# Last learned layer of a graph network: one unit less added on VectorE per quad, node features transposed once and copied twice

## Time and profile before

| | before |
|---|---|
| median of 3 runs | 13,915.83 us (13,912.0 to 13,923.61) |
| the profiled execution's own time, its span | 13,926.05 us, 13,924.0 us |
| busy over the whole span: TensorE, VectorE, ScalarE, GpSimd | 41%, 37%, 16%, 57% |
| busy in 11,800 to 12,300 us: TensorE, VectorE, ScalarE, GpSimd | 448.39, 462.19, 279.52, 379.05 us |
| TensorE's granted clock in that stretch | 0.97 |

### The profile page before, as it was taken

How to read it: one execution, slowest core, us unless ns; L and a number is a source line. 1 busy time by engine, 2 the same in 40 slices (tenths; PEclk the granted TensorE clock), 3 DMA queues, 4 the chain that set the end, 5 groups by cost and what they waited for, 6 DMA issues and landing times. The chain is left out here.

```text
span 13924.0 us, 192692 instructions
## 1 busy us (share of the span) xinstructions
PE 5776.9 (41%) x81726; PEld 5122.3 (37%) x81726; DVE 5168.7 (37%) x5503; ACT 2181.5 (16%) x3067; POOL 7934.8 (57%) x7346
## 2 busy tenths in 40 slices
PE   1000000000000289888988000000007889888679
PEld 0000000000000178787888000000006777777568
DVE  4545454000000711011101132322316989999711
ACT  0111110000000000000000121111104555555300
POOL 5777776777777230203020777777676777777230
PEclk6555555555555599989998555555558999999889
DMA  4545452000000079777976211111110111111169
GB/s 147 185 163 183 162 182 93 0 0 0 0 0 0 23 278 343 298 278 281 342 298 256 38 40 34 36 37 34 30 25 22 40 40 40 33 40 40 35 251 336
DMA packets 506692, 1622.27 MB, mean 117 GB/s; under 512 B 223736, under 2 KB 306032, under 8 KB 414768
## 3 DMA queue, kind: packets, MB, share of 16 engines
q1 hardware_dynamic: 252928, 1371.92, 26.6%
q0 software_dynamic: 234368, 154.18, 5.8%
q10 hardware_dynamic: 18608, 84.35, 1.5%
HBM read 1262.49 MB, written 352.41 MB: 116 GB/s over the span
## 5 line engine op out<-in xcount | busy, mean ns | idle before, releaser
L204 POOL DMA_INDIRECT z_l<-table,idx_l x1568 | 1913.2, 1220 | 686.8 <-issue 490.8
L889 POOL DMA_INDIRECT adj<-worth,sq x1568 | 1660.6, 1059 | 548.0 <-issue 511.9
L204 POOL DMA_INDIRECT g_l<-table_l,idx_l x1568 | 1658.3, 1058 | 524.8 <-issue 514.7
L204 POOL DMA_INDIRECT g_gat<-table,idx_gat x1568 | 1625.9, 1037 | 559.0 <-issue 540.4
L1996 PE MATMUL p_t<-prod,ident 128*128 128x192 f32 x9464 | 1782.4, 339 | 153.4 <-issue 91.1
L1996 PEld LDWEIGHTS p_t<-prod,ident 128*128 128x128 f32 x9464 | 1567.3, 195 | 224.7 <-issue 170.5
L1102 PE MATMUL p_cnt<-hi,lo 128*128 128x98 bf16 x1568 | 264.4, 262 | 2186.6 <-issue 1993.3
L1102 PEld LDWEIGHTS p_cnt<-hi,lo 128*128 128x128 bf16 x1568 | 143.0, 122 | 2308.0 <-issue 2103.3
L995 DVE TENSOR_TENSOR lo<-p_sv,lo_f 128x1792 bf16<-128x1792 f32 x112 | 226.1, 2019 | 1978.8 <-remote 1586.1
L1090 PE MATMUL p_h<-wd,emb_s 80*128 80x128 f32 x392 | 104.1, 444 | 2032.5 <-DMA emb_s<-in_emb_t 978.9
L1660 PE MATMUL pr<-diag,ones 128*128 128x256 f32 x2 | 1.2, 712 | 2233.7 <-DVE diag L1678 2233.7
(11 more groups left out here) (470 smaller groups left out, 11107.3 us busy)
## 6 DMA issues: line engine op xcount, KB each, us to landing
cells_cheb<-adj SPq DMA_DIRECT2D x560, 1344.0 KB
adj<-zeros SPq DMA_DIRECT2D x28, 7056.0 KB
cells_l<-adj SPq DMA_DIRECT2D x140, 1344.0 KB
cells_cheb<-adj SPq DMA_DIRECT2D x56, 672.0 KB
gat_rows<-prod_gat ACTq DMA_DIRECT2D x28, 952.0 KB
g_l<-table_l,idx_l POOLq DMA_INDIRECT x1568
start_rows<-zeros SPq DMA_DIRECT2D x28, 896.0 KB
scanned_rows<-msg_l ACTq DMA_DIRECT2D x28, 896.0 KB
```

Of the source, the lines that this page charges most:

```text
L204: return pool.indirect_dma_start(out=dest, out_offset=None, in_=table_ap, in_offset=bass.IndirectOffsetOnAxis(ap=index, axis=0))
L889: pool.indirect_dma_start(out=adj, out_offset=bass.IndirectOffsetOnAxis(ap=cell[:, t:t + 1], axis=0), in_=worth_u[:, t:t + 1], in_offset=N ...
```

```diff
-            ADDED = (7, 7, 3, 3, 4, 2, 3, 2, 2, 2, 3, 3, 7, 7)
+            ADDED = (6, 6, 2, 2, 3, 1, 2, 1, 1, 1, 2, 2, 6, 6)
...
-                p_zt, p_ht = p_z[:, 0:4 * P], p_z[0:64, 4 * P:8 * P].bitcast(BF16)
+                p_zt, p_ht = p_z[0:64, 0:4 * P], p_z[0:64, 4 * P:8 * P].bitcast(BF16)
...
                             for t in range(4):
-                                for half in range(2):
-                                    nc.tensor.transpose(p_zt[64 * half:64 * half + 64, t * P:(t + 1) * P], zs[b][:, 4 * q + t, :], ident_h[:])
+                                nc.tensor.transpose(p_zt[:, t * P:(t + 1) * P], zs[b][:, 4 * q + t, :], ident_h[:])
                                 last = nc.tensor.transpose(p_ht[:, t * P:(t + 1) * P], hs[b][:, 4 * q + t, :], ident_b[:])
...
-                            A.activation(zt[q % 2], p_zt, ACT.Copy)
+                            for half in range(2):
+                                A.activation(zt[q % 2][64 * half:64 * half + 64], p_zt, ACT.Copy)
                             A.activation(ht[q % 2][0:64], p_ht, ACT.Copy)
```

## The result

| | before | after |
|---|---|---|
| median of the runs of the comparison | 13,919.72 us (10 runs) | 14,095.14 us (14,014.14 to 14,173.25, 10 runs) |
| ratio after / before | | 1.0114, 95% interval 1.0087 to 1.0141 |
| the profiled execution's span | 13,924.0 us | 14,070.3 us |
| VectorE busy over the span | 5,168.7 us | 5,098.3 us |
| ScalarE busy over the span | 2,181.5 us | 2,451.3 us |

The account below looks back on a forecast made before the run. The prediction took VectorE to set the pace in the last learned layer, TensorE following closely. Its terms, -78 us for VectorE, +36 for ScalarE's copies and +15 for TensorE, sum to -27 us; it forecast 13,886 us, range 13,845 to 13,940.

Parts of the forecast that it names:

- sum of -27 us: Whole program: 78 us off VectorE, 36 us back through ScalarE's copies and 15 us through TensorE's extra work.
- VectorE sets the pace: Last learned layer: VectorE, busy 462.19 of 500 us, loses one 200 ns unit in each of 392 quads, 78 us less.
- TensorE's added work: Middle quads, where 14 units become 15: TensorE has little room, so perhaps 15 us of the gain come back.
- TensorE and ScalarE terms: Last learned layer: 15 us back for TensorE's extra work, 36 us for the longer wait ahead of the fill scan.
- TensorE gains 0.32 us a quad: Each quad: two more matmul instructions cost 0.32 us, four fewer transposes count nothing back; about 4.5 us per chunk.
- ScalarE's copy, 0.595 us a quad: First two quads: added copies and an earlier VectorE lengthen the fill scan's wait by 1.3 us a chunk, 36 us in all.
- The strongest way to the other side: After each loop turn TensorE may set the pace; half its added 4.5 us per chunk shows, 63 us: +21 us, 13,937 us.

## Why the prediction was wrong

The prediction was 13,886 us, some 30 us faster, in a range up to 13,940; the kernel took 14,095 us, 1.1% slower. (Its sum of -27 us from 13,916 gives 13,889; the 3 us change nothing.) The main cause: the change takes 2.5 us of VectorE's work from each of 28 chunks and gains nothing by it, as VectorE's waits rise from 6.4 to 13.4 us a chunk. In a chunk without a disturbance one wait takes the gain back; in others, most of all those in which ScalarE and VectorE jump back in their loop, waits of some 8 to 14 us come on top. The unit that TensorE has to sum in addition is enough to bring the loss about: with the table alone changed the kernel was slower by 1.3% (0.8 to 1.9%), and with the table changed in quads 2 to 11 alone by 2.4% (1.5 to 3.2%). Why it makes the waits so long is not shown. The halves don't add up: the split transposes and copies alone cost 0.6%, and both halves together 1.1%.

1. *VectorE sets the pace, so 200 ns less in 392 quads is 78 us less, of which TensorE's added work takes back 15.* The 200 ns were right (1,559 to 1,359 ns for seven and six units). The step that failed first is that the 78 us come off the program. VectorE did set the pace of an undisturbed chunk before: it waited 0.2 to 0.6 us of some 86.5. But TensorE was the next limit and close. In one such chunk it was busy for 81.5 of 86.5 us, and 14 x 0.33 = 4.6 us of matmuls were moved onto it. With the change TensorE is busy for 83.9 of 86.1 us, VectorE works 2.8 us less and waits 2.8, and the chunk takes as long as before. The sum of its TensorE and ScalarE terms had 51 us coming back; these waits alone give back all of the 78.

2. *TensorE gains 0.32 us a quad and gets nothing for four transposes less.* Right: in the middle of a chunk, where TensorE has no gap, ScalarE's copies of the sums came 6.25 us apart with 14 units and 6.58 us apart with 15, 0.33 us more. Eight transposes into one half start within 0.41 us as twelve into two halves did within 0.42. By the Trainium skill (TensorEngine Tiling (Array Packing), "Key Properties") different tiles of the array can load weights and multiply in parallel; the trace agrees.

3. *ScalarE's copy, 0.595 us a quad, lengthens the wait ahead of the fill scan by 1.3 us a chunk, 36 us in all.* The duration was right (587 ns for the second copy), and that wait did grow: in undisturbed chunks from 0.2 to 0.6 us up to 2.8 or 2.9. In total it grew by only 8 us (32.6 to 40.9), as in disturbed chunks VectorE arrives there late. Most of it isn't the copy's doing: in an undisturbed chunk with the units alone changed it is 1.9 us, in two with the copies alone it is nothing. The copies still cost: alone they made the kernel 0.6% slower (0.3 to 1.0%), with one chunk of 24 over 120 us in a profiled execution that was the second fastest of its nine runs.

4. *The strongest way to the other side, +21 us, has TensorE catch up slowly after each turn of the loop.* The direction was right and the size far too small: 66 of the 107 us lost in 24 chunks lie in those with a turn (98.8 to 104.8 us). Nor is it TensorE's own work that is late there. In eight of these eleven chunks TensorE stood 8 to 13 us until ScalarE, just after its jump, copied a finished sum out (before, its longest wait in such a chunk was 3.2 to 8.1 us); its waits for such copies, into the output buffer of every second chunk, rose from 30.6 to 123.1 us in 2,200. The turn is not the only place: with the three engines' loops written out the changed kernel was still 0.9% slower than the kernel before, and 6 of 24 chunks took 139 to 154 us.

5. *What the sum had no term for.* It priced work, and no wait that grows by itself. In many of the longest waits of the variants TensorE gives out one instruction per 0.70 us or a multiple of it, with nothing to wait for, and the packets of the instruction queue, otherwise 16 to 19 us apart, come up to 80 us apart. The waits in the profiled execution of the changed kernel are not of this kind: there TensorE stands for ScalarE. I read both as code that doesn't arrive; no row names what a sequencer waits for, and gaps between packets may follow from a wait as well as make it. By the Trainium skill (Runtime: NRT & Kernel Launch, "Instruction fetch mechanics") an engine's instructions are refilled in blocks of 16 KiB through a DMA queue of its own while the current block runs; the 654 packets with 10.72 MB in the profile of the kernel before agree with the size. The same section holds that this fetching is hidden since issue is slower than the fill; if the waits are late code, as I read them, these traces contradict it. It also holds that a taken branch can force a fetch and that writing loops out is preferred: so it was for the kernel before (-1.6%, against runs that were slow for it), not for the changed one (+0.9% against the kernel before, where with its loops it stood at +1.1%).

What starves the engines is not settled. It is not the message store and start-row load of 896 KB alone: with both cut to a 56th the kernel before moved by -0.2% and the changed kernel stayed 1.0% above before. In the changed kernel with its loops written out they may have a share, as it stood at +0.9% with full transfers and at +0.1% with cut ones, on different chips. Another candidate is GpSimd's gathers. Over the traces of eleven kernels (10,800 to 13,200 us) 117 of VectorE's waits were longer than 8 us: 84 ended while GpSimd was in a pause of over 3 us or within 1 us of one, though such pauses make up 13% of the time; 60 of them ended 2 to 6 us after its last gather. While VectorE works, part of the gathers take up to 2.7 us instead of 0.94, and the kernel before written out, whose GpSimd waited for an index once in 2,000 us (21.2 us), has one long chunk in 24. The kernel with the units changed in quads 2 to 11 waits 550.5 us for indices in the same stretch. It would fit that a VectorE with less to do, or standing, lets the gathers go out faster, and that the wait feeds itself until they are done. But this is a coincidence in time, and GpSimd's pauses may also follow from the waits; slowing or moving the gathers wasn't tried.

## What to carry to other kernels

Before moving work off the busiest engine, take one undisturbed round of the loop and add up how long the engine that gets the work stands idle in it. Here that was 5 us of 86, and 4.6 us were moved onto it, so next to nothing was left to gain. A high busy share (92% for VectorE, 90% for TensorE) names the first limit and not the distance to the second. Look at the disturbed rounds by themselves: at a turn of the loop TensorE stood 8 to 13 us for one copy of ScalarE's, several times the 2.8 us that VectorE had given up, and this wait grew by a change that touched neither the jump nor this copy. An engine that gives out single instructions at even, wide distances and waits for no other is a sign that its own work isn't the reason.

## What the runs showed of the hardware

- A ScalarE copy from PSUM of 64 partitions by 512 takes 587 ns, one of 128 partitions 595 ns: splitting by partitions doubles the cost.
- Twelve transposes into two halves of the partitions and eight into one take the same, 0.42 and 0.41 us.
- TensorE in one long wait gave out instructions at multiples of 0.70 us for some 35 us, against 0.05 us for transposes otherwise. In and after this wait, and after the turn at 11,532 us in the changed kernel, its granted clock was 0.50, the lower of its two levels (1.2 GHz): ten matmuls of the sum then take 3.54 us, where fourteen take 2.54 us at the upper (granted clock 1.00).
- With the loops of three engines written out, the kernel before took 1.6% less than beside it with loops, with 23 of 24 chunks of the layer under 90 us against 13 of 24 (one profiled execution each).
- The same kernel, unchanged, took 13,933 and 13,931 us on two chips and 14,142 us on a third (medians of 12, 19 and 19 runs).
